# The order of GpSimd's and SyncE's work around four groups of row maxima in a transformer block

## The edit

Two orders change, and nothing else: no instruction is added or taken away, and the streams of PE, DVE and ACT are word for word the same.

First, POOL walks a list of its own. For each `maxima` item at place n of the plan, it is looked whether `probs` items with a mask follow within six places and end at least five places ahead of `maxrows` of the same group; if so, the maxima go right behind the last of these. This holds for four of the sixteen groups: s = 1 (behind the mask of pair 1), s = 2 (behind pair 5), s = 3 (behind pair 11) and s = 7 (behind pairs 61 and 63).

Second, SP issues the stacks of block 1 in two pieces: parts 2 and 1 where all stood before, and part 0 (six DMAs) behind the maxima DMAs of s = 1.

```diff
+    pool_plan = list(plan)
+    for n, it in enumerate(plan):
+        if it[0] == "maxima":
+            turn_at = plan.index(("maxrows", it[1]))
+            masks = [m for m in range(n + 1, min(n + 7, turn_at - 4)) if plan[m][0] == "probs"
+                     and plan[m][5] == 1 and plan[m][4] >= TPB * plan[m][2]]
+            if masks:
+                pool_plan.remove(it)
+                pool_plan.insert(pool_plan.index(plan[masks[-1]]) + 1, it)
...
-            def stack_block(b):
-                for part in reversed(range(PARTS)):
+            def stack_block(b, which=range(PARTS)):
+                for part in reversed(which):
...
                     if s == 0:
-                        stack_block(1)
+                        stack_block(1, range(1, PARTS))
+                    if s == 1:
+                        stack_block(1, range(1))
...
-            for it in plan:
+            for it in pool_plan:
```

## The program it belongs to

```python
q, k, v = proj(Wq, bq), proj(Wk, bk), proj(Wv, bv)      # (1, 16, 2048, 8)
scores = einsum('bhqd,bhkd->bhqk', qc, k) * scale       # for chunks of queries
scores = where(k_pos > q_pos, -inf, scores)
m = max(scores, axis=-1)                                # a maximum for each row
p = softmax(scores - m)
oc = einsum('bhqk,bhkd->bhqd', p, v)
x = layernorm(x + out @ Wo.T + bo)                      # and then the experts
```

## Baseline

| | us |
|---|---|
| median of three runs | 592.15 |
| the profiled execution, its own time | 591.83 |
| its span in the trace | 590.1 |
| PE busy | 531.4 (90%) |
| DVE busy | 454.6 (77%) |
| ACT busy | 365.4 (62%) |
| POOL busy | 143.0 (24%) |
| PE waiting for a POOL mask, from 30 to 62 us | 2.2, in two waits |
| PE waiting for the placed maxima, from 30 to 62 us | 2.5, in two waits |

### One profiled run, no edit

One profiled execution on the slowest core, in us unless ns is written; L12 is line 12 of the kernel. 1 busy time (PEld: TensorE's weight loads), 2 busy tenths in 40 slices (PEclk: granted clock), 3 DMA queues, 4 the chain that ended last, 5 costly groups with the idle time before them and its releaser, 6 DMA issues.

```text
span 590.1 us, 14322 instructions
## 1 busy us (share of the span) xinstructions
PE 531.4 (90%) x5417; PEld 222.9 (38%) x5417; DVE 454.6 (77%) x765; ACT 365.4 (62%) x805; POOL 143.0 (24%) x268
## 2 busy tenths in 40 slices
PE   5488889897999999999999999999999999998880
PEld 3243433343334333333333334333334226654460
DVE  4776898986999899898989879879734335777683
ACT  3035667564677667778787877777786974322350
POOL 4522221211111111010101002002013246224744
PEclk9668999997999999999999999999998999999995
DMA  6332002401000420101000000000001012211223
GB/s 153 106 107 59 2 3 56 135 29 29 3 29 3 128 62 2 29 2 29 1 3 28 1 30 2 2 4 1 1 3 54 11 28 58 46 55 32 47 68 93
DMA packets 28884, 22.62 MB, mean 38 GB/s; under 512 B 3529, under 2 KB 28049, under 8 KB 28817
## 3 DMA queue, kind: packets, MB, share of 16 engines
q1 hardware_dynamic: 26848, 18.43, 11.0%
q0 software_dynamic: 1536, 3.15, 3.0%
q10 hardware_dynamic: 432, 0.13, 0.1%
HBM read 8.00 MB, written 4.06 MB: 20 GB/s over the span
## 4 chain that ended last, share of the span: by engine, by line
PE 69%; DVE 12%; issue 5%; POOL 5%; ACT 4%; SPq 2%; DMA 2%; POOLq 0%; DVEq 0%; ACTq 0%
PE out_ps L1326 24%; PE ring_ps L1305 19%; PE score_ps L1269 10%; DVE part_max L1007 5%; PE score_ps L1417 3%; SPq L626 2%; ACT probs L882 2%; PE ring_ps L1337 2%; PE score_ps L1305 2%; PE ring_ps L1434 1%; PE score_ps L1276 1%; PE ring_ps L1236 1%; POOL k_stack L822 1%; ACT oT L896 1%; PE score_ps L1369 1%
## 5 line engine op out<-in xcount | busy, mean ns | idle before, releaser
L882 ACT ACTIVATE probs<-ring_ps 128x512 f32<-128x512 f32 (+3 forms) x608 | 290.4, 531 | 112.9 <-PE ring_ps L1305 110.3
L1007 DVE TENSOR_REDUCE part_max<-score_ps 128x2 f32<-128x1024 f32 (+3 forms) x320 | 326.9, 1061 | 42.7 <-PE score_ps L1269 20.1
L1326 PE MATMUL out_ps<-probs,v_aug 128*32 128x256 f32 (+3 forms) x2304 | 179.1, 382 | 7.9 <-POOL probs L742 5.9
L1305 PE MATMUL ring_ps<-q_stack,k_stack 64*128 64x512 bf16 (+3 forms) x1216 | 180.5, 352 | 6.3 <-ACT probs L882 3.1
L1269 PE MATMUL score_ps<-k_stack,q_stack 64*128 64x512 bf16 (+3 forms) x640 | 120.1, 361 | 13.1 <-DVE part_max L1007 7.1
L1326 PEld LDWEIGHTS out_ps<-probs,v_aug 128*32 128x32 f32 x2304 | 46.2, 108 | 97.2 <-ACT probs L882 47.8
L1305 PEld LDWEIGHTS ring_ps<-q_stack,k_stack 64*128 64x128 bf16 x1216 | 54.3, 95 | 70.2 <-ACT probs L882 37.5
L742 POOL TENSOR_SCALAR_AFFINE_SELECT probs<-probs 128x512 f32<-128x512 f32 x64 | 40.5, 634 | 153.1 <-ACT probs L882 153.0
L1269 PEld LDWEIGHTS score_ps<-k_stack,q_stack 64*128 64x128 bf16 x640 | 33.8, 95 | 87.3 <-issue 46.5
L753 POOL CAST max_parts<-row_max 128x16 bf16<-128x16 f32 x48 | 9.5, 198 | 131.6 <-DVE row_max L1015 129.5
L809 POOL DMA_INDIRECT qk_parts<-xs_dram,q_stack x30 | 30.9, 1029 | 26.6 <-DVE q_stack L1134 18.8
(11 more groups left out here) (180 smaller groups left out, 404.0 us busy)
## 6 DMA issues: line engine op xcount, KB each, us to landing
q_stack<-qk_parts SPq DMA_DIRECT2D x36, 128.0 KB, 2.4
k_stack<-qk_parts SPq DMA_DIRECT2D x36, 128.0 KB, 2.4
sorted_dram<-q_stack SPq DMA_DIRECT2D x30, 64.0 KB, 1.5
x_sb<-in_L_attn_x_dram SPq DMA_DIRECT2D x4, 256.0 KB, 4.2
w_gu<-n_L_ffn_expert_gate_dram SPq DMA_DIRECT2D x8, 128.0 KB, 2.2
w_gu<-in_L_ffn_expert_up_dram SPq DMA_DIRECT2D x8, 128.0 KB, 2.3
wd<-n_L_ffn_expert_down_dram SPq DMA_DIRECT2D x8, 128.0 KB, 2.3
xs_dram<-qk_f SPq DMA_DIRECT2D x4, 256.0 KB, 2.3
```

The source lines that it names most:

```text
L882: act.activation(probs[:, u % RING, 0:w], bank(("probs", u))[:, 0:w], ACT.Exp, scale=SCALE).then_inc(probs_ready, 1)
L1007: dve.tensor_reduce(out=part_max[:, s % 2, t, 2 * hp:2 * hp + 2, c], in_=score_ps[:, m % 2, :, 0:w], axis=AX.X, op=ALU.max).then_inc(score ...
L1305: last = mm(bank(unit)[:, 0:w], k_stack[half, j // TPB, rows, hh, keys], q_stack[half, B % 2, rows, hh, skip:BLK], start=rows == MAIN, sto ...
L1326: last = mm(out_ps[at:at + 32, lo:hi], v_aug[:, j, h * VC:h * VC + 32], probs[:, (4 * k + i) % RING, lo - skip:hi - skip], start=j == 0 an ...
```

## A guess before measuring

PE, busy 531.4 of 590.1 us, was taken as the bound, so its idle time and clock count. Early -2.7 and late -4.0 us from 591.83 give 585.1, 585.4 as median; own range 583.0 to 587.5, whole 582.5 to 589.0.

## On the chip

The edit saved 1.2% of the run time.

| | before | after |
|---|---|---|
| median of ten runs each, us | 592.19 (590.49 to 594.26) | 585.0 (582.58 to 589.45) |
| the profiled execution, its own time | 591.83 | 587.26 |
| its span | 590.1 | 585.5 |

The ratio is 0.9878, with a 95% interval from 0.9854 to 0.9901: the change takes 7.2 us off. 585.4 was predicted. The profiled execution of after is one of its slower ones, and its trace shows only 4.6 us of the gain. That difference is the most instructive part of the case.

What follows compares the result with a forecast made beforehand.

Steps and rivals of the forecast that it cites:

- Group s = 1: At maxrows of s = 1, maxima behind pair 1's mask: a new PE stall, +1.3 us, bounds 0 and 1.3.
- Group s = 2: PE's wait for pair 5's mask near 48 us goes, -1.27 us; 0.15 us left at maxrows.
- SP: Placed maxima of s = 1 issued from 43.2: PE's 1.40 us wait goes, even at slow 4.0; stacks cost nothing.
- The clock after the two waits: PE's clock from 50 to 58 us stays at 2.4 GHz: -0.65 us, bounds 0 and 1.7, 0.15 of maxrows included.
- Group s = 3: PE's 0.90 us wait for pair 11's mask ahead of 59.71 goes, perhaps 0.2 left: -0.7 us.
- Group s = 7: PE's 2.97 us mask wait ahead of 137.44 goes and the clock holds: -4.0 us, bounds -2.97 and -4.5.
- DVE sets it: Behind the mask of s = 7, DVE's reads, not PE's own path (-4.5), limit the gain to -4.0 us.
- The sum: Whole kernel: early -2.7 and late -4.0 make -6.7 us.
- Rival A: New gap at maxrows of s = 1 keeps clock down, early part worth about zero: 588 us, chance 0.18.
- Rival B: DVE is the bound in block 2; -4.0 us at s = 7 shrink to about -1: 588.1, chance 0.10.
- C: Exponentials arrive later, so every mask wait stays and only the placed maxima count: 591.7 us, chance 0.07.
- D: After the gap at 40.7 PE stays at 1.2 GHz; slower than before from 13.5 us of it; 595, chance 0.04.

Runs made afterwards that it cites:

- after_again: The changed kernel itself, run once more beside the version without the s = 1 move: 583.09 us (5 runs), 0.9857.
- without_s1: The changed kernel, but with the maxima of s = 1 left where they were before: 584.24 us (6 runs), 0.9865.
- sp_only: The kernel before with only SP's new order, POOL's order as before: 589.28 us (12 runs), 0.9948.
- fill_late: The kernel before plus 24 useless matmuls on PE in its wait for the mask of s = 7: 590.66 us (12 runs), 0.9973.
- pool_only: The kernel before with POOL's maxima moved for all four groups, SP's order as before: 586.81 us (6 runs), 0.9912.
- early_only: The kernel before with the maxima of s = 1, 2 and 3 moved and SP's new order: 589.5 us (12 runs), 0.9942.
- s1_only: The kernel before with only the maxima of s = 1 moved, SP as before: 591.84 us (12 runs), 0.9998.
- fill_early: The changed kernel plus five useless matmuls on PE ahead of the stall at maxrows of s = 1: 585.55 us (5 runs), 0.989.
- late_only: The kernel before with only the maxima of s = 7 moved, SP as before: 587.31 us (6 runs), 0.9924.
- without_s1_again: Repeat of the changed kernel with the maxima of s = 1 left in place, beside the changed kernel: 583.45 us (5 runs), 0.9857.
- pushed: The changed kernel with the maxima of s = 1 left in place, plus four useless matmuls at its maxrows: 584.85 us (6 runs), 0.9889.

## Afterwards

### Why the prediction was right, step by step

**Group s = 1.** +1.3 was predicted, a stall of 1.18 measured, `maxrows` at 42.05 as said. What it costs in time is less clear: 0.9 in the early piece of the profiles, and nothing that the medians can tell. With SP's old order it costs nothing at all.

**Group s = 2.** The mask wait of 1.27 went, and 0.20 was left at `maxrows` (predicted 0.15; 0.18 in `after_again`).

**SP.** The maxima were issued at 43.29 (43.2 predicted) and the last stack at 49.72 (49.1). The wait went and block 1's scores were not late. In `after_again` PE took the placed rows at 48.14 without waiting, in `without_s1` at 47.54:

```profile
47.54 0.61 PE L1320 MATMUL ring_ps<-q_stack,k_stack 64*128 64x512 bf16 x4
```

SP's two issues there:

```profile
42.95 1.54 SPq L664 DMA_DIRECT2D q_stack<-max_rows  x2
```

The second of them begins at 43.7, so the rows were there at most 3.8 us later, and the slow bound of 4.0 was not reached. Whether the small transfer inherited the backlog of the stacks at all, as by the rule of the Trainium skill, "DMA: Bandwidth & Descriptors", "Queues, rings and completion order", that the prediction uses, none of these rows tells. (The stacks ahead of the maxima are eighteen before the change, not the sixteen of the prediction; no term hangs on it.)

**The clock after the two waits.** -0.65 was predicted between bounds of 0 and 1.7. The level holds at 1.00 from 48 to 58 in after. In the profile of `sp_only` it was enough to take one of the two waits away. In `after_again`, with the known waits (+1.18 - 1.27 - 1.40 + 0.18 - 0.90 = -2.2), the early part is -3.4, which by subtraction leaves 1.2 for the clock; the term held 0.8 for it, since 0.15 of wait was counted in. Its size is within the bounds, its share is not measured apart.

**Group s = 3.** -0.7 predicted. The wait of 0.90 went wholly: PE has no idle ahead of 58.84. Ahead of the next `maxrows` 0.14 is left (59.51 to 59.65), of the 0.2 that was allowed for.

**Group s = 7.** The mask ended at 134.68, and 0.57 of that is how much later this whole stretch ran than in before (`out_proj` 1 at 130.95 against 130.38): 134.1 in the old count, 134.2 predicted. The wait for DVE came as said, until 137.38. -4.0 was predicted with DVE setting it, and -4.45 came. The step "DVE sets it" is half right. DVE does have a queue: four reads stand in a row behind 137.73, and the third of them, the one that began at 143.80 before, begins at 139.99, 139.42 in the old count, where 139.8 was predicted; the reads follow each other by 1.13 us and not by 1.2. But PE does not wait for DVE again up to `out_turn` 2, where -4.45 is PE's own path, near the bound of -4.5. Some 30 us later, at `maxrows` of s = 8, -4.22 is kept; what took the 0.23 was not traced. `fill_late` shows what the term is made of.

**The sum.** -6.7 predicted, -7.2 measured; -8.5 by the later five runs. The parts measured apart (-3.4 and -4.5) make -7.9. That the median came within 0.4 of the forecast is in part luck. In `after_again` the two terms are worth -3.4 and -4.4, each more than predicted, and a further -1.2 lies in the rest, for which the prediction had nothing; the executions with the late rise of the clock pull the other way.

**Rival A** had 0.18, and it happened in the profiled execution of after (and, by the mean clock, in one more of the 15): behind the new gap the clock stayed at 0.50 up to 48.1 and the early part shrank to 0.7. In `after_again` it did not happen. The prediction said that it would come and go between runs, and that no single trace can show it; the Trainium skill, "TensorE: Matmul & The Clock Gate", "What's actually happening", has the gate running freely. By that rule the two profiles of one program may differ as they do, and they agree with it: 44.40 against 41.73. The rows point at what decided it: the gap begins at 42.05 - 1.18 = 40.9 in after, before the level had risen, and the level then rose at 48.1. In `pool_only` the gap began at 40.6 and the level rose at 44.9; in `early_only` it began at 40.8 and the level rose at 45.5. In `after_again` the gap began at 40.6 too, but the level had risen at 40.5; in `s1_only` it began at 42.7, and the level had risen at 42.4. Without the stall the level rose between 40.7 and 43.4 in every profile. So in the three profiles where the gap came first the rise is 3 us or more later than in those of the others that started at the same time (40.7 to 41.8), and in the two where it came second it is not. In `fill_early`, where the same stretch ahead of the rise is filled with work, the rise is at 41.5. That is how they lie; the fill is the one experiment on it, with one profile, and why the rise took until 48.1 in after and only until 44.9 and 45.5 in the others is open.

**Rival B** is refuted by `late_only`, **C** by both traces. **D** did not happen: the longest stretch at half level from the gap on that a profile shows was 7 us, about half of the 13.5 from which it would decide.

Not foreseen at all: half levels at new places (106 to 110, and 448) and the loss of the one at 454. They move single executions by 1 to 1.5 us in either direction; the forecast is nearer to the median of the runs than to either of the two profiled executions.

None of the kernels is measurably better than the changed one.

### What to carry to other kernels

On an engine with one instruction stream, look for small work whose input is late standing ahead of work whose input lies ready, and follow both chains: a stall costs nothing while another queue holds the same consumer back (`s1_only`, 0.9998) and shows in the trace once that queue is cured (0.9 us of the early piece), so the two orders are judged together. A wait of 3 us of TensorE can cost more than itself, here 4.45: 2.55 for the wait and 1.90 for the clock behind it. Where it can't be removed, matmuls of no use in it can win back the second part, as 24 of them did here. Before a profile's sum is held against a median, cut two profiles of the same program at fixed instructions: here they differ by 4.7 us, more than most of the terms.

### What the runs showed of the hardware that was not expected

- The same program's span was 585.5 and 580.8 in two profiles. Of the 4.7, 2.7 lie where the clock rose at 48.1 and not at 40.5, and 1.2 where it fell near 110 in one of them.
- Behind `maxrows` of s = 4 no kernel's work is changed up to s = 7; some 30 us behind it PE has gaps of up to 0.8 us, waiting for DVE. The level fell there or just behind in five profiles of thirteen, with 1.0 to 1.3 us lost. PE's own activity does not tell the five from the eight: from 29 to 33 us behind `maxrows` of s = 4, where the fall comes in the last microsecond or right behind, it is busy for 2.31 or 2.32 of 4 us in all thirteen. Here before, where the level held, and `without_s1_again`, where it fell 0.3 us later:

```profile
106.44:110.44 4.00, 2.31 (x36) 1.10 (x35) 4.00 (x9) 0.89 (x4) 1.47 (x2) 1.00 0.73 201
```

```profile
101.92:105.92 4.00, 2.31 (x35) 1.10 (x35) 4.00 (x9) 0.89 (x4) 1.45 (x2) 1.00 0.71 201
```

- 24 matmuls of no use, 2.79 us in a wait, made the kernel faster by 0.3% (0.9973, 0.9954 to 0.9992).
- In four profiles (`late_only`, `sp_only`, `s1_only`, `pushed`) all is 2.1 to 2.4 us later from the very start: `maxrows` of s = 0 stands at 34.4 to 34.7 and not at 32.1 to 32.4. The code up to there is that of the others. PE's own matmuls there take about twice as long, here in before and in `late_only`:

```profile
13.79 1.96 PE L1236 MATMUL ring_ps<-xT,wT 128*128 128x512 f32 x4 [0.78 <-ACT xT L858]
```

```profile
15.12 3.75 PE L1249 MATMUL ring_ps<-xT,wT 128*128 128x512 f32 x4 [0.78 <-ACT xT L871]
```

  So by the durations this too is the level of the clock, though the granted clock of both profiles reads 1.00 from 12 to 19 us. The mean granted clock of an execution does not show these 2 us.
